# Four gate rows sent through DRAM, a bias spread by TensorE, and shorter last tiles

### What does this kernel compute?

```python
g = sigmoid(x @ Wg[0] + bg[0])                    # one gate per token
h[t] = (1 - g[t]) * h[t-1] + g[t] * x[t]          # scan over the tokens
x = layernorm(x + h @ Wout.T + bout)
x_prev = shift_by_one_token(x)
xr, xk = mu_r*x + (1-mu_r)*x_prev, mu_k*x + (1-mu_k)*x_prev
out = sigmoid(xr @ W_r.T) * (square(relu(xk @ W_k.T)) @ W_v.T)
return layernorm(x + out)
```

### Which lines change?

The gates of steps 4 to 7 take another way: TensorE transposes the 128 x 4 logits to four rows (`logit_row`, one transpose), ScalarE puts the sigmoid of them into a 4 x 128 tile (`gate_row`), one DMA writes it to DRAM (`row_out`), and a second reads it back to all partitions (the queue's `spread`). `gate_cols`, TensorE's `spread` and `gate_all` are no longer called for these steps. The bias is loaded as one row, spread by a matmul with a row of ones (`bias_spread`) and copied to SBUF by ScalarE (`bias_copy`). The last two tiles have two GpSimd operations each in place of four, and VectorE normalizes both with (x - mean) * rstd. All five lists of calls are put in another order; `keep_warm` is called eight times in both. The diff, cut to its core; the lists are shown at their start and end:

```diff
+        bias_row = sb("bias_row", [1, C])
+        ones = sb("ones", [1, P])
...
-        norm_tile = [sb(f"norm_tile{k}", [P, 4]) for k in range(2)]
+        norm_tile = [sb(f"norm_tile{k}", [P, 2]) for k in range(2)]
...
+        def wide(s):
+
+            if s < BY_ROW:
+                return s_gate_wide, upto(s)
+            return s_spread[s % 2], 16 * ((s - BY_ROW) // 2 + 1)
...
+            def row_out(s):
+                sp.wait_ge(s_gate_rows, s - BY_ROW + 1)
+                if s >= BY_ROW + 2:
+                    sp.wait_ge(s_row_out[s % 2], 16)
+                    sp.wait_ge(s_spread[s % 2], 16)
+                sp.dma_start(rows_dram[s % 2].rearrange("(k p) -> k p", p=P), gate_rows[s % 2][:, :]).then_inc(s_row_out[s % 2], 16)
+
+            def spread(s):
+                sp.wait_ge(s_row_out[s % 2], 16 * ((s - BY_ROW) // 2 + 1))
+                sp.wait_ge(s_decay, upto(s - 2))
+                sp.wait_ge(s_gated, upto(s - 3))
+                if s >= BY_ROW + 2:
+                    sp.wait_ge(s_spread[s % 2], 16)
+                sp.dma_start(gate_wide[s % 2][:, :], rows_dram[s % 2:s % 2 + 1, :].to_broadcast([P, GROUP])).then_inc(s_spread[s % 2], 16)
...
-            load_xT(4); load_x(5); load_xT(5); load_xT(6); load_x(6); load_xT(7); load_x(7); store(0); store(1)
+            load_xT(4); load_x(5); load_xT(5); load_xT(6); load_x(6); row_out(4); spread(4); load_xT(7)
+            row_out(5); load_x(7); spread(5); row_out(6); spread(6); row_out(7); spread(7); store(0); store(1)
...
             def bias_rows():
-                pool.wait_ge(s_bout, 16)
+                pool.wait_ge(s_bias, 1)
...
-                pool.wait_ge(s_gate_wide, upto(s))
+                pool.wait_ge(*wide(s))
...
             def small2_tile(k):
-                n, m = norm_tile[k - 2], moments[k - 2]
-                signal = s_small_tile[k - 2]
+                n = norm_tile[k - 2]
                 pool.wait_ge(s_stats_tile[k - 2], 2)
-                gp.tensor_scalar(n[:, 1:2], m[:, 1:2], 1.0, EPS, ALU.mult, ALU.add).then_inc(signal, 1)
-                gp.tensor_scalar(n[:, 0:1], m[:, 0:1], -1.0, 0.0, ALU.mult, ALU.add).then_inc(signal, 1)
-                pool.wait_ge(signal, 2)
-                gp.tensor_tensor(n[:, 2:3], n[:, 1:2], minus_half[:, 0:1], ALU.pow).then_inc(signal, 1)
-                pool.wait_ge(signal, 3)
-                gp.tensor_tensor(n[:, 3:4], n[:, 0:1], n[:, 2:3], ALU.mult).then_inc(s_ln_tile[k - 2], 1)
+                gp.tensor_scalar(n[:, 0:1], moments[k - 2][:, 1:2], 1.0, EPS, ALU.mult, ALU.add).then_inc(s_small_tile[k - 2], 1)
+                pool.wait_ge(s_small_tile[k - 2], 1)
+                gp.tensor_tensor(n[:, 1:2], n[:, 0:1], minus_half[:, 0:1], ALU.pow).then_inc(s_ln_tile[k - 2], 1)
...
-            bias_rows(); bias_first(0); gated(0, 1); bias_first(1); add_bias(1); small1(0, 0); gated(1, 0)
-            gated(1, 1); small1(0, 1); weight_low(0); add_bias(2); gated(2, 0); gated(2, 1); hid_low(2, 0)
...
+            bias_rows(); bias_first(0); gated(0, 1); bias_first(1); gated(1, 0); small1(0, 0); gated(1, 1)
+            add_bias(1); small1(0, 1); gated(2, 0); gated(2, 1); weight_low(0); add_bias(2); hid_low(2, 0)
...
+            def gate_row(s):
+                act.wait_ge(s_logit_rows, s - BY_ROW + 1)
+                if s >= BY_ROW + 2:
+                    act.wait_ge(s_row_out[s % 2], 16)
+                sc.activation(gate_rows[s % 2][:, :], wg_bank[0:TILES, C:C + P], ACT.Sigmoid, bias=bg_col[0:TILES, :]).then_inc(s_gate_rows, 1)
+
+            def bias_copy():
+                act.wait_ge(s_bias_spread, 1)
+                sc.activation(bias[:, 0, :], wg_bank[:, C:2 * C], ACT.Copy).then_inc(s_bias, 1)
...
-                act.wait_ge(s_gate_wide, upto(s, 2 if p is None else p + 1))
+                if s >= BY_ROW:
+                    act.wait_ge(*wide(s))
+                    act.wait_ge(s_scan, upto(s - 1))
+                else:
+                    act.wait_ge(s_gate_wide, upto(s, 2 if p is None else p + 1))
...
-            act.dma_start(bias[:, 0, :], bout.rearrange("(a n) -> a n", a=1).to_broadcast([P, C])).then_inc(s_bout, 16)
+            act.dma_start(bias_row[:, :], bout.rearrange("(a n) -> a n", a=1)).then_inc(s_bout, 16)
...
-                n, o = norm_tile[k - 2], o_tok[s % ROW_BUFS][:, k, :]
-                v.tensor_scalar(o, o, n[:, 2:3], n[:, 3:4], ALU.mult, ALU.add).then_inc(s_last_norm2[k], 1)
-
+                o = o_tok[s % ROW_BUFS][:, k, :]
+                v.tensor_scalar(o, o, moments[k - 2][:, 0:1], norm_tile[k - 2][:, 1:2], ALU.subtract, ALU.mult).then_inc(s_last_norm2[k], 1)
...
-            gated(0, 0); scan(0, 0); scan(0, 1); res1(0, 0); stats1(0, 0); dot(2, 0); dot(2, 1); res1(0, 1)
-            stats1(0, 1); scan(1, 0); scan(1, 1); mix(0, 1, 0); dot(3, 0); mix(0, 0, 0); dot(3, 1); res1(1, 0)
...
-            stats2_tile(2); gate_v_tile(3); res2_tile(3); stats2_tile(3); norm2(7, 3)
...
+            gated(0, 0); scan(0, 0); res1(0, 0); scan(0, 1); stats1(0, 0); dot(2, 0); scan(1, 0); res1(0, 1)
+            dot(2, 1); stats1(0, 1); scan(1, 1); dot(3, 0); mix(0, 1, 0); dot(3, 1); mix(0, 0, 0); scan(2, 0)
...
+            res2(7, 0); stats2(7, 0); gate_v_tile(2); res2_tile(2); gate_v_tile(3); stats2_tile(2); res2_tile(3)
+            stats2_tile(3); norm2(7, 2); norm2(7, 3)
...
+            def bias_spread():
+                pe.wait_ge(s_ones, 1)
+                pe.wait_ge(s_bout, 16)
+                t.matmul(wg_bank[:, C:2 * C], ones[:, :], bias_row[:, :], start=True, stop=True).then_inc(s_bias_spread, 1)
...
+            def logit_row(s):
+                pe.wait_ge(s_dot, upto(s - len(WIDE_LOGITS)))
+                t.transpose(wg_bank[0:TILES, C:C + P], gate[s % 2][:, 0, :], ident[:, :]).then_inc(s_logit_rows, 1)
...
-            logits(0, 0); logits(0, 1); keep_warm(); keep_warm(); attn(0, 0); logits(1); wg_rows(); attn(0, 1)
-            keep_warm(); keep_warm(); transpose_y(0, 0); keep_warm(); keep_warm(); keep_warm(); spread(2)
-            attn(1, 0); transpose_y(0, 1); keep_warm(); k_prod(0, 0); attn(1, 1); spread(3); r_prod(0, 0)
-            v_prod(0, 0); attn(2, 0); k_prod(0, 1); transpose_y(1, 0); r_prod(0, 1); attn(2, 1)
...
+            keep_warm(); keep_warm(); wg_rows(); logits(0, 0); bias_spread(); logits(0, 1); keep_warm()
+            attn(0, 0); logits(1); keep_warm(); attn(0, 1); keep_warm(); keep_warm(); keep_warm()
+            transpose_y(0, 0); keep_warm(); spread(2); attn(1, 0); transpose_y(0, 1); k_prod(0, 0); attn(1, 1)
+            spread(3); r_prod(0, 0); logit_row(4); attn(2, 0); v_prod(0, 0); k_prod(0, 1); transpose_y(1, 0)
+            r_prod(0, 1); attn(2, 1); logit_row(5); transpose_y(1, 1); v_prod(0, 1); attn(3, 0); r_prod(1, 0)
...
+    ins.append(nc.dram_tensor("rows_dram", (2, GROUP), F32, kind="Internal").ap())
```

More of the change, by code:

```diff
@@ L17 @@
 WIDE_LOGITS = (0, 1)
+BY_ROW = 4
 X_BUFS, XT_BUFS, ROW_BUFS = 5, 4, 3
@@ L28, in halved, with build @@
     return s in (FIRST, LAST)
-def build(nc, x, xT, cols, WoutT, bout, WrT, WkT, WvT, out):
+def build(nc, x, xT, cols, WoutT, bout, WrT, WkT, WvT, rows_dram, out):
     B, T, C = x.shape
@@ L76, in build @@
         gate = [sb(f"gate{b}", [P, 2, TILES]) for b in range(2)]
+        gate_rows = [sb(f"gate_rows{b}", [TILES, P]) for b in range(2)]
         gate_wide = [sb(f"gate_wide{b}", [P, GROUP]) for b in range(2)]
@@ L123, in build @@
         s_omm = sem("s_omm")
+        s_ones = sem("s_ones")
+        s_bias_spread = sem("s_bias_spread")
+        s_bias = sem("s_bias")
         s_bias_tiles = sem("s_bias_tiles")
@@ L133, in build @@
         s_gate_wide = sem("s_gate_wide")
+        s_logit_rows = sem("s_logit_rows")
+        s_gate_rows = sem("s_gate_rows")
+        s_row_out = [sem(f"s_row_out{b}") for b in range(2)]
+        s_spread = [sem(f"s_spread{b}") for b in range(2)]
         s_decay = sem("s_decay")
@@ L344, in _ @@
             pool.wait_ge(s_const, 2)
-            bias_rows(); bias_first(0); gated(0, 1); bias_first(1); add_bias(1); small1(0, 0); gated(1, 0)
-            gated(1, 1); small1(0, 1); weight_low(0); add_bias(2); gated(2, 0); gated(2, 1); hid_low(2, 0)
[L347 to L354, removed]
+            bias_rows(); bias_first(0); gated(0, 1); bias_first(1); gated(1, 0); small1(0, 0); gated(1, 1)
+            add_bias(1); small1(0, 1); gated(2, 0); gated(2, 1); weight_low(0); add_bias(2); hid_low(2, 0)
+            hid_low(2, 1); add_bias(3); small1(1); gated(3, 0); gated(3, 1); weight_low(1); add_bias(4)
+            add_bias(5); hid_low(3, 0); hid_low(3, 1); small1(2); gated(4, 0); res2(0, 0); gated(4, 1)
+            gated(5, 0); res2(0, 1); hid_low(4, 0); hid_low(4, 1); gated(5, 1); small1(3); small2(0); res2(1, 0)
+            gated(6, 0); hid_low(5, 0); res2(1, 1); hid_low(5, 1); add_bias(6); small1(4); gated(6, 1)
+            res2(2, 0); hid_low(6, 0); gated(7, 0); gated(7, 1); hid_low(6, 1); res2(2, 1); small2(1); small1(5)
```

(119 more changed lines are left out.)

### What does the profiler show before the change?

The page is one execution under the profiler, slowest core; times in us unless marked ns, Lnnn a source line. Parts: engine busy times, 40 slices in busy tenths (PEclk is TensorE's granted clock), DMA queues, the critical chain, the costliest instruction groups (busy, mean ns, idle before and its releaser), DMA issues.

```text
span 135.9 us, 2324 instructions
## 1 busy us (share of the span) xinstructions
PE 122.8 (90%) x678; PEld 108.0 (79%) x678; DVE 106.5 (78%) x203; ACT 103.8 (76%) x208; POOL 94.7 (70%) x140
## 2 busy tenths in 40 slices
PE   0689969999999999999999999999999999999900
PEld 0377859889998899889988988899888888989800
DVE  0084999999988997989999689949748977685761
ACT  3040676986987997979897796998879979959770
POOL 2059799779899998965799498851686338356662
PEclk9999999999999999999999999999999999999996
DMA  3799999994951080008044804000400030404444
GB/s 99 193 377 357 360 276 357 335 292 179 204 194 69 0 154 5 0 0 154 5 77 81 153 2 154 0 5 6 148 0 0 25 134 0 154 0 154 150 147 171
DMA packets 13324, 17.58 MB, mean 129 GB/s; under 512 B 768, under 2 KB 10624, under 8 KB 13312
## 3 DMA queue, kind: packets, MB, share of 16 engines
q1 hardware_dynamic: 12016, 13.63, 29.3%
q0 software_dynamic: 1008, 3.67, 14.2%
q10 hardware_dynamic: 288, 0.13, 0.7%
HBM read 9.57 MB, written 4.19 MB: 101 GB/s over the span
## 4 chain that ended last, share of the span: by engine, by line
PE 79%; DMA 5%; DVE 5%; POOL 5%; issue 2%; SPq 1%; POOLq 0%; DVEq 0%
PE y_bank L813 20%; PE v_bank L824 19%; PE attn_bank L748 15%; PE k_bank L777 8%; DMA x_tok<-x 5%; PE k_bank L800 4%; PE y_bank L766 4%; PE k_bank L787 3%; PE k_bank L795 2%; PE gate_bank L730 2%; DVE hidden L569 2%; PE y_bank L763 1%; POOL gx L279 1%; POOL gx L285 1%; POOL norm_tile L335 1%
## 5 line engine op out<-in xcount | busy, mean ns | idle before, releaser
L813 PE MATMUL y_bank<-wr,mixed_r 128*128 128x256 f32 x128 | 30.1, 379 | 0.0
L824 PE MATMUL v_bank<-wv,k_act 128*128 128x256 f32 x120 | 28.4, 379 | 0.0
L813 PEld LDWEIGHTS y_bank<-wr,mixed_r 128*128 128x128 f32 x128 | 23.6, 190 | 3.1
L319 POOL TENSOR_TENSOR o_tok<-o_tok,y_tok 128x512 f32<-128x512 f32 x14 | 18.5, 1321 | 9.7 <-DVE o_tok L631 9.5
L824 PEld LDWEIGHTS v_bank<-wv,k_act 128*128 128x128 f32 x120 | 22.0, 190 | 2.5
L285 POOL TENSOR_TENSOR gx<-x_chan,gate_wide 128x512 f32<-128x512 f32 x14 | 18.6, 1362 | 1.7 <-ACT gate_wide L384 1.7
L435 ACT ACTIVATE shifted<-y_bank,one_minus_mu 128x512 f32<-128x512 f32 x24 | 15.1, 685 | 4.1 <-PE y_bank L766 4.1
L292 POOL TENSOR_TENSOR hidden_lo<-hidden,hidden_hi 128x512 fp32r<-128x512 f32 x12 | 15.8, 1331 | 3.4 <-ACT hidden_hi L400 3.4
L304 POOL TENSOR_TENSOR norm<-norm,minus_half 128x4 f32<-128x4 f32 (+1 forms) x18 | 16.8, 936 | 1.5
L569 DVE TENSOR_TENSOR_SCAN hidden<-gate_bank,hidden,gx 128x512 f32<-128x512 f32 x12 | 15.2, 1275 | 0.7 <-issue 0.5
L478 ACT ACTIVATE o_tok<-o_tok,norm 128x256 f32<-128x256 f32 x28 | 15.3, 609 | 0.0
(11 more groups left out here) (98 smaller groups left out, 275.0 us busy)
## 6 DMA issues: line engine op xcount, KB each, us to landing
x_tok<-x SPq DMA_DIRECT2D x8, 512.0 KB, 8.9
x_chan<-xT SPq DMA_DIRECT2D x7, 512.0 KB, 9.5
x_tok<-bias_tiles POOLq DMA_DIRECT2D x7, 512.0 KB, 4.8
out<-o_tok SPq DMA_DIRECT2D x7, 512.0 KB, 3.0
x_chan<-xT SPq DMA_DIRECT2D x2, 256.0 KB, 4.7
wout<-WoutT SPq DMA_DIRECT2D x1, 256.0 KB, 6.2
wk<-WkT SPq DMA_DIRECT2D x1, 256.0 KB, 8.4
wr<-WrT SPq DMA_DIRECT2D x1, 256.0 KB, 8.7
```

The costliest lines, as they stand in the source:

```text
L319: gp.tensor_tensor(pair(o_tok[s % ROW_BUFS], p), pair(o_tok[s % ROW_BUFS], p), pair(y_tok[s % ROW_BUFS], p), ALU.add).then_inc(s_res2, 1)
L813: last = t.matmul(y_bank[p][:, (k % 2) * C:(k % 2 + 1) * C], mixed_r[s % 2][:, h, k * P:(k + 1) * P], wr[:, h, :], start=(h == 0), stop=(h ...
L824: last = t.matmul(v_bank[:, (k % 2) * C:(k % 2 + 1) * C], k_act[s % 2][:, h, k * P:(k + 1) * P], wv[:, h, :], start=(h == 0), stop=(h == H ...
```

### How fast was the old version?

| | |
|---|---|
| measured time, median | 138.44 us |
| profiled execution: time / span | 137.84 us / 135.9 us |
| TensorE matmul busy | 122.8 us (90%) |
| VectorE busy | 106.5 us (78%) |
| ScalarE busy | 103.8 us (76%) |
| GpSimd busy | 94.7 us (70%) |
| mean granted TensorE clock | 0.991 |
| chain that ended last | PE 79%, DMA 5%, DVE 5%, POOL 5%, issue 2% |

### What was predicted before the run?

The prediction took TensorE to bound the kernel and summed 138.44 - 1.3 (four spreads) - 0.7 (tail) + 0.7 (start) = 137.1 us, with a range of 135.4 to 138.9 us.

### Faster or slower?

Run time went up by 1.7%.

The changed kernel takes 141.06 us (median, 140.24 to 142.45 in 4 runs) against 138.47 us before: a ratio of 1.0171, 95% interval 1.0123 to 1.0218. It is slower by 1.7%, where 137.1 us had been forecast. Ratios leave disturbed executions out and so can differ a little from the quotient of two medians.

A forecast was written before the change was run, and what follows sets the result against it.

The forecast's parts named there:

- TensorE runs without a gap: TensorE's stretch from 20.47 to 127.60 us: no gaps, so only what leaves its list counts there.
- A way to the other side: TensorE's stream: the new order of all five lists opens gaps; three waits of about 1 us would give 139.8 us.
- the transfers of the gate rows: New DMA pair of each step: requested many microseconds before its gate is needed, so no wait counted.
- The four spreads, 1.3 us less: TensorE's long stretch: four spreads of 0.44 us each become single transposes of about 0.11 us, 1.3 us less.
- The tail, taken as 0.7 us shorter: Last two tiles: two GpSimd operations in place of four and no queuing behind each other, 0.7 us less.
- The start, taken as 0.7 us longer: Step 1: other VectorE work between its two scans ends the second near 21.0 us, not 20.33 us; 0.7 us more.

### Why was the prediction wrong?

The kernel became 1.7% slower, not 1.0% faster, because the new order of GpSimd's list put two calls where TensorE had to wait for a transfer. The row transposes and the short tiles did not cost the time; of the new way of the gates, only one product that stood waiting for it did. The larger cause is one call, the accumulating DMA that adds the bias to the tokens of step 1. The change issues it at 17.7 us, behind both gate products of that step, where before it went out at 13.2 us. It needs 8.4 us, so the residual sum waited for it until 26.2 us and TensorE stood still for 2.0 us. Moving that call alone back to its old place took the ratio to the old kernel from 1.0171 to 1.0072, 1.4 us. Putting it late in the old kernel, with nothing else changed, made the same wait of 2.0 us and cost 2.8%; in that profile about 2.0 us more went to a lower granted clock behind the wait.

**That TensorE runs without a gap, so that only what leaves its list counts: this failed.** The trace of before showed a stream without a gap from 20.5 us to 127.6 us, and the prediction took the gaplessness as given and subtracted. But it was the old order of all five lists that made it so, and the change replaced that order. After it TensorE stood still for 3.84 us in this stretch: 2.0 us for the late bias, 1.2 us for the low halves of step 4, and 0.7 us for a normalization of step 0 that ScalarE's new list puts behind two calls of step 2, a wait that stayed in all but one of the kernels with calls moved back. A way to the other side of this kind had been named, with 139.8 us for three waits, but at another place, and it was left outside the range. The diff showed `add_bias(1)` moved behind two gate products of 1.3 us each; its slack could have been read from the old trace: issued at 13.2 us, up to 9.4 us to land, first used at 23.6 us, so about 1 us to spare, and the change issues it 4.5 us later.

**That the transfers of the gate rows are asked for many microseconds ahead, so that no wait is counted: this failed for step 5.** The row left ScalarE at 40.2 us and its gate was on all partitions 9.5 us later. GpSimd's product had stood ready for 2.0 us by then, and it held up the low halves of step 4 behind it in the same list, for which TensorE stood still for 1.2 us. With that product alone put behind the low halves the wait was gone and the time was 139.9 us; with both calls moved, this one and the bias transfer, the ratio to the old kernel was 1.0026, no loss that could be measured. How long the way through DRAM took differed with the loads under way, as the issues of the changed kernel on the queue show (start us, us of issue). The read back waits for the write, so the distance between the two is the write's time:

```profile
40.21 0.26 SPq L239 DMA_DIRECT2D rows_dram<-gate_rows  x1
40.52 1.09 SPq L223 DMA_DIRECT2D x_tok<-x  x1
45.34 0.33 SPq L247 DMA_DIRECT2D gate_wide<-rows_dram  x1
53.75 0.26 SPq L239 DMA_DIRECT2D rows_dram<-gate_rows  x1
54.92 0.33 SPq L247 DMA_DIRECT2D gate_wide<-rows_dram  x1
```

While loads are under way the same 2 KB take 5.13 us, in a quiet stretch 1.17 us. The Trainium skill, in "DMA: Bandwidth & Descriptors", section "Anatomy of one DMA", fits a DMA's time (for those issued from GpSimd) as about 2.0 us plus its bytes at 436 GB/s. For the 512 KB of the bias, which GpSimd issues, that is an estimate of 3.2 us; here it took 4.7 us at the least and 8.4 us under load. For the 2 KB of a row, which another queue issues, the same fit would give an estimate of 2.0 us; here it was 1.2 to 5.1 us. So the measurement decides. The same page, in "Rules for kernel authors", advises to issue a DMA early and to wait on it late; the two kernels in which only the place of the bias transfer was changed agree with it: early, the one became 1.0% faster, late, the other 2.8% slower.

**The four spreads, 1.3 us less, were sized rightly.** A transpose for a row took 0.11 us and a spread of four 0.44 us. Yet the rest of the stretch, without the waits, was only 0.89 us shorter, although one `keep_warm` of 0.45 us, counted at nothing, had moved out of the stretch to the start as well. The first products behind the two longer waits took 1.99 and 1.67 us where such products took 1.73 and 1.44 us without a wait, 0.5 us more; for the other 0.4 us no cause is shown.

**The tail, taken as 0.7 us shorter, was 0.52 us longer.** The term was too large and a wait was overlooked. With the new last two tiles alone in the old kernel VectorE's last operation came 1.0 us sooner, but the tail was only 0.5 us shorter and the time 0.3 us (ratio 0.9979, interval up to 1.0002). In the changed kernel, GpSimd's small operations of step 7 waited 1.2 us for a normalization that the new order puts behind the last sigmoid; VectorE's last operation was still 0.56 us sooner behind TensorE's last products, but from its end to the end of the span it was 3.27 us and not 2.19 us. Putting the normalization back ahead of the last relu, on top of the two calls moved, shortened the tail from 8.75 to 7.90 us and gave 137.96 us, 0.4% under the old kernel.

**The start, taken as 0.7 us longer, came out shorter in one execution and longer in another.** The forecast put 2.1 us of other work between the two scans of step 1; 1.8 us were there. But the first of them started at 15.0 us in the changed kernel and at 16.9 us with both calls moved, where before it started at 17.8 us. In the changed kernel's profile TensorE's spread of step 2 began at 19.50 us, 0.97 us sooner than before; with both calls moved it began at 21.36 us, 0.89 us later. That is a difference between executions: it is there in the first logits of TensorE, at 4.7 and 4.4 us, long before the first call that differs (at 12.8 us, one DMA issue while GpSimd would have stood idle). They took 1.34 us in the one and 2.05 us in the other:

```profile
4.67 1.34 PE L762 MATMUL k_bank<-x_chan,col 128*128 128x256 f32 x4
```

```profile
4.38 2.05 PE L762 MATMUL k_bank<-x_chan,col 128*128 128x256 f32 x4
```

The profile shows the granted clock as 1.00 there, but the trace's records of it begin, at full speed, only at 5.3 us in the first and at 11.8 us in the second; ahead of that nothing is recorded. In the five traces of the changed kernel and its variants the record begins at 5.1, 5.3, 6.4, 11.6 and 11.8 us, and the spread of step 2 at 19.3, 19.5, 20.3, 21.2 and 21.4 us. In the three of the old kernel and its variants it begins at 10.5, 11.1 and 12.8 us, and the spread at 20.5, 20.9 and 21.5 us. So with a record as late as in the old kernel the changed start is 0.2 to 0.3 us longer (an estimate from these eight traces), and with an early one up to 1.1 us shorter. In the new list TensorE's first instruction, a `keep_warm`, starts at 1.5 us, in the old one the first logits at 4.4 us; whether that makes the early record likelier, no run tested. This also bears on why the kernel with both calls moved came out 0.8 us above what was expected of it.
